# Value transposes moved from the projections' PSUM bank to the two Gram banks, with new instruction orders

### Which function is being tuned?

```python
qkv = x @ W_qkv.T;  z = x @ W_z.T;  a = x @ W_a.T;  b = x @ W_b.T
mixed = silu(causal_conv4(qkv, conv_w))          # 4 taps along the sequence
q, k, v = split(mixed)                           # 16 key heads, 32 value heads, 128 wide
q, k = l2norm(q) * 128 ** -0.5, l2norm(k)
g, beta = -exp(A_log) * softplus(a + dt_bias), sigmoid(b)
for t in range(128):                             # state: [16 x 32, 128, 128]
    state = state * exp(g[t])
    delta = (v[t] - k[t] @ state) * beta[t]
    state = state + outer(k[t], delta)
    o[t] = q[t] @ state
o = rms_norm(o) * norm_w * silu(z)
x = layernorm(x + o @ W_out.T)
# then cross attention and feed-forward, untouched but for waits at their start
```

### What was edited?

Four transposes of a v tile now write to gram_k (first value head) or gram_q (second) instead of vz_bank, and ScalarE scales them out of there. The next step's z waits for the second convolution of v, and no longer for the scaled values. In return the Gram products wait until the values issued ahead of them are scaled, and the transposes wait until the factors of the Gram products issued ahead of them are made. The wait for a stored block moves from the store to the piece that reads it back and to the next block load. All lists are new, the ramp's too, and the ramp begins one step earlier. The lists for VectorE and TensorE, and the rest, cut:

```diff
-LEAD = 14
+LEAD = 15
...
     ORDER = {
-        "pe": [(solve, "last", 0, -1), (solve, "upd5", 0, 0), (vz, "v", 1, 0), (output, "ot", 1, -2), (solve, "pair", 0, 0),
-               (kq, "qq", 0, 8), (kq, "gram", 0, 8), (output, "oo", 0, -2), (vz, "turn", 0, 0), (output, "oo", 1, -2),
-               (solve, "u", 0, -1), (kq, "turn", 0, 8), (vz, "turn", 1, 0), (solve, "u", 1, -1), (kq, "proj", 0, 9),
-               (vz, "z", 0, 1), (output, "o", 0, -1), (vz, "v", 0, 1), (output, "o", 1, -1), (kq, "proj", 1, 9),
-               (solve, "z5", 0, 1), (vz, "z", 1, 1), (output, "ot", 0, -1)],
+        "pe": [(kq, "gram", 0, 7), (kq, "qq", 0, 7), (solve, "upd5", 0, -1), (output, "ot", 0, -3), (kq, "turn", 0, 7),
+               (solve, "pair", 0, -1), (output, "ot", 1, -3), (vz, "z", 1, -1), (kq, "proj", 0, 8), (output, "oo", 0, -3),
+               (output, "oo", 1, -3), (solve, "last", 0, -2), (vz, "v", 1, -1), (solve, "u", 0, -2), (solve, "u", 1, -2),
+               (vz, "turn", 0, -1), (output, "o", 0, -2), (kq, "proj", 1, 8), (vz, "z", 0, 0), (vz, "turn", 1, -1),
+               (output, "o", 1, -2), (vz, "v", 0, 0), (solve, "z5", 0, 0)],
...
+        "dve": [(kq, "factors", 3, 7), (kq, "conv", (0, 3), 8), (vz, "conv", (1, 1), -1), (vz, "conv", (1, 2), -1),
+                (vz, "conv", (1, 3), -1), (solve, "upd5", 1, -1), (output, "var", 0, -2), (solve, "upd5", 2, -1),
+                (kq, "conv", (1, 1), 8), (kq, "conv", (1, 2), 8), (kq, "conv", (1, 3), 8), (kq, "scan", 0, 8),
+                (output, "var", 1, -2), (vz, "conv", (0, 1), 0), (vz, "conv", (0, 2), 0), (kq, "diag", 0, 8),
+                (solve, "upd5", 0, 0), (kq, "norm", 0, 8), (vz, "conv", (0, 3), 0), (kq, "inverse", 0, 8),
+                (output, "gate", 0, -2), (kq, "qq", 0, 8), (kq, "coef", 0, 8), (output, "gate", 1, -2), (kq, "minus", 0, 8),
+                (solve, "upd6", 0, -1), (kq, "factors", 0, 8), (kq, "factors", 1, 8), (kq, "factors", 2, 8),
+                (kq, "conv", (0, 1), 9), (output, "add", 0, -2), (output, "add", 1, -2), (kq, "conv", (0, 2), 9)],
...
         def block_load(g, t, arg):
             if t == 0:
                 sp_.wait_ge(spilled, (g + 1) * (PER_G * SPILLS))
+                if not first(g):
+                    sp_.wait_ge(x_stored, g * 32)
...
-                sp_.wait_ge(x_stored, (g + 1) * 32)
 
         def prefetch(g, t, arg):
             n, par = g * PER_G + t, t % 2
+            sp_.wait_ge(x_stored, (g + 1) * 32)
...
         def gram(g, t, arg):
...
+            if issued["turn"] > 0:
+                pe.wait_ge(v_scaled, issued["turn"])
+            issued["gram"] += 1
...
         def z_piece(g, t, w):
             n = g * PER_G + t
             if w == 0:
                 if not first(n):
-                    pe.wait_ge(v_scaled, n * 2)
+                    pe.wait_ge(v_conv, n * 2)
...
         def turn(g, t, h):
-            n = g * PER_G + t
-            if h == 0:
-                pe.wait_ge(v_conv, n * 2 + 2)
+
+            n = g * PER_G + t
+            pe.wait_ge(v_silu, n * 2 + (h + 1))
+            if n > 0:
+                pe.wait_ge(v_scaled, n * 2 + (h - 1))
+            if issued["gram"] > 0:
+                pe.wait_ge(factors_done, issued["gram"] * 4)
             else:
-                pe.wait_ge(v_scaled, n * 2 + 1)
-            pe.wait_ge(v_silu, n * 2 + (h + 1))
+                pe.wait_ge(gates_v, 2)
             for b in range(TB):
-                last = nc.tensor.transpose(vz_bank[:, b * P:(b + 1) * P], vT[:, h, b * P:(b + 1) * P], ident[:, 0:P])
-            last.then_inc(vz_proj, 1)
+                last = nc.tensor.transpose(gram_banks[h][:, b * P:(b + 1) * P], vT[:, h, b * P:(b + 1) * P], ident[:, 0:P])
+            last.then_inc(v_turned, 1)
+            issued["turn"] += 1
```

More of the change, by code:

```diff
@@ L71, in delta_attention @@
     kq_bank, vz_bank = bank[0], bank[1]
-    gram_k, gram_q = bank[2], bank[3]
+    gram_k, gram_q = gram_banks = bank[2], bank[3]
     bank_a, bank_b = bank[4:6], bank[6:8]
@@ L134, in delta_attention @@
     x_rounded, x_split = sem("x_rounded"), sem("x_split")
-    kq_rounded, kq_split = sem("kq_rounded"), sem("kq_split")
-    vz_rounded, vz_split = sem("vz_rounded"), sem("vz_split")
-    wo_rounded, wo_split = sem("wo_rounded"), sem("wo_split")
+    rounded, kq_split = sem("rounded"), sem("kq_split")
+    vz_split = sem("vz_split")
+    wo_split = sem("wo_split")
     dec_loaded, dec_stored = halves("dec_loaded"), sem("dec_stored")
@@ L151, in delta_attention @@
     v_conv, v_silu, z_gated, v_scaled = sem("v_conv"), sem("v_silu"), sem("z_gated"), sem("v_scaled")
+    v_turned = sem("v_turned")
     s_loaded, r_loaded = halves("s_loaded"), halves("r_loaded")
@@ L181, in delta_attention @@
     RAMP = {
[L182 to L210, removed]
+        "pe": [(kq, "qq", 0, 7), (solve, "u", 0, -3), (output, "oo", 1, -3), (output, "o", 0, -2), (vz, "turn", 0, -1),
+               (vz, "v", 1, -2), (vz, "z", 0, -1), (output, "o", 1, -2), (kq, "turn", 0, 7), (vz, "v", 0, -1),
+               (output, "ot", 0, -2), (output, "ot", 1, -2), (solve, "upd5", 0, -1), (solve, "z5", 0, 0),
+               (solve, "u", 1, -3), (vz, "z", 1, -1), (output, "oo", 0, -2), (kq, "proj", 0, 8), (vz, "turn", 1, -1),
+               (kq, "proj", 1, 8), (kq, "gram", 0, 8), (gates, "turn", 0, 11), (solve, "last", 0, -2),
+               (solve, "pair", 0, 0)],
@@ new lines, in delta_attention @@
+        "act": [(kq, "tap", 1, 9), (vz, "tap", 1, 0), (vz, "scale", 0, 0), (output, "square", 1, -1),
+                (solve, "prefetch", 0, 2), (vz, "silu", 1, 0), (kq, "silu", 0, 9), (output, "scale", 0, -1),
+                (vz, "z", 0, 1), (kq, "silu", 1, 9), (gates, "decay", 0, 11), (solve, "u", 0, -1), (output, "scale", 1, -1),
+                (gates, "copy", 0, 11), (gates, "exp", 0, 15), (vz, "tap", 0, 1), (vz, "scale", 1, 0),
+                (output, "round", 0, -1), (output, "round", 1, -1), (kq, "square", 0, 9), (solve, "z5", 0, 1),
+                (solve, "z5", 1, 1), (kq, "rows", 0, 9), (solve, "u", 1, -1), (vz, "silu", 0, 1), (elim, "turn", 0, 4),
+                (kq, "tap", 0, 10), (vz, "z", 1, 1), (solve, "z6", 0, -2), (output, "square", 0, 0),
+                (solve, "readout", 0, -1)],
@@ new lines, in delta_attention @@
+        "dve": [(gates, "first", 0, 14), (solve, "upd6", 0, 0), (vz, "conv", (0, 1), -1), (output, "var", 0, -2),
+                (kq, "conv", (1, 3), 8), (vz, "conv", (0, 2), -1), (vz, "conv", (0, 3), -1), (gates, "one", 0, 16),
+                (gates, "softplus", 0, 16), (output, "var", 1, -2), (kq, "scan", 0, 8), (vz, "conv", (1, 1), -1),
+                (kq, "diag", 0, 8), (output, "gate", 0, -2), (solve, "upd5", 0, 0), (output, "gate", 1, -2),
+                (kq, "norm", 0, 8), (kq, "inverse", 0, 8), (kq, "coef", 0, 8), (kq, "qq", 0, 8), (kq, "minus", 0, 8),
+                (kq, "factors", 0, 8), (gates, "beta", 0, 15), (vz, "conv", (1, 2), -1), (kq, "factors", 1, 8),
+                (gates, "read", 0, 18), (solve, "upd5", 1, 0), (vz, "conv", (1, 3), -1), (kq, "factors", 2, 8),
+                (kq, "factors", 3, 8), (kq, "conv", (0, 1), 9), (solve, "upd5", 2, 0), (kq, "conv", (0, 2), 9),
+                (output, "add", 0, -2), (kq, "conv", (0, 3), 9), (kq, "conv", (1, 1), 9), (output, "add", 1, -2),
+                (kq, "conv", (1, 2), 9)],
@@ new lines, in delta_attention @@
+        "pool": [(elim, "rows", 1, 5), (output, "rstd", 1, -1), (elim, "rows", 2, 5), (vz, "split", 0, 0),
+                 (vz, "split", 1, 0), (vz, "split", 2, 0), (elim, "rows", 3, 5), (output, "split", 0, -1),
+                 (output, "split", 1, -1), (output, "split_wo", 0, 0), (output, "rstd", 0, 0), (elim, "rows", 4, 5),
+                 (kq, "split", 0, 9), (kq, "split", 1, 9), (kq, "norm", 0, 10), (vz, "split", 3, 0), (elim, "rows", 0, 6)],
+        "sp": [(elim, "load", 0, 2), (kq, "weights", 0, 6), (solve, "prefetch", 0, -6), (vz, "weights", 0, -23),
+               (kq, "decay", 0, 6), (output, "weights", 0, -3), (elim, "store", 0, 2), (kq, "spill", 0, 6)],
@@ new lines, in delta_attention @@
+        "act": [(kq, "tap", 0, 9), (solve, "prefetch", 0, 2), (solve, "readout", 0, 0), (vz, "tap", 1, 0),
+                (solve, "u", 0, -1), (kq, "silu", 0, 9), (vz, "scale", 0, 0), (output, "square", 0, -1), (kq, "tap", 1, 9),
+                (vz, "silu", 1, 0), (solve, "u", 1, -1), (vz, "z", 0, 1), (vz, "scale", 1, 0), (kq, "silu", 1, 9),
+                (output, "square", 1, -1), (vz, "tap", 0, 1), (solve, "z5", 0, 1), (kq, "square", 0, 9),
+                (solve, "z5", 1, 1), (output, "scale", 0, -1), (kq, "rows", 0, 9), (output, "scale", 1, -1),
+                (output, "round", 0, -1), (output, "round", 1, -1), (solve, "z6", 0, 1), (elim, "turn", 0, 4),
+                (vz, "silu", 0, 1), (vz, "z", 1, 1)],
@@ L237, in delta_attention @@
+        "pool": [(output, "split", 1, -2), (elim, "rows", 0, 4), (vz, "split", 0, 0), (elim, "rows", 1, 4),
```

(81 more changed lines are left out.)

1 line of the change is left out of this document (removed).

### What did one profiled run look like?

The page is one execution under the profiler, slowest core; times in us unless marked ns, Lnnn a source line. Parts: engine busy times, 40 slices in busy tenths (PEclk is TensorE's granted clock), DMA queues, the critical chain, the costliest instruction groups (busy, mean ns, idle before and its releaser), DMA issues.

```text
span 2212.2 us, 51523 instructions
## 1 busy us (share of the span) xinstructions
PE 1938.7 (88%) x18726; PEld 1575.6 (71%) x18726; DVE 1738.2 (79%) x3985; ACT 1480.1 (67%) x3855; POOL 1181.0 (53%) x1828
## 2 busy tenths in 40 slices
PE   5548999999999999999999999998887798999995
PEld 4436887787888788887877888787776555666652
DVE  4779889988988988898898889886443567888863
ACT  3226777677767777777677677767666356888873
POOL 3175676857667585766758576675722212232221
PEclk9679999999999999999999999999999588999986
DMA  4436445454554545455455544544240200000000
GB/s 144 136 116 195 149 123 172 135 168 132 174 159 124 159 148 167 133 167 153 137 152 152 172 132 149 160 133 141 81 121 25 78 2 2 3 5 7 7 11 17
DMA packets 264092, 251.26 MB, mean 114 GB/s; under 512 B 201984, under 2 KB 209552, under 8 KB 263328
## 3 DMA queue, kind: packets, MB, share of 16 engines
q1 hardware_dynamic: 245408, 180.85, 26.0%
q10 hardware_dynamic: 18432, 67.12, 11.1%
HBM read 153.23 MB, written 94.67 MB: 112 GB/s over the span
## 4 chain that ended last, share of the span: by engine, by line
PE 31%; DVE 27%; POOL 25%; issue 8%; ACT 5%; DMA 3%; SPq 2%; DVEq 0%; ACTq 0%; POOLq 0%
POOL outer L413 9%; POOL blk L416 8%; DVE coup_out L937 6%; PE bank L657 6%; DVE read_out L939 5%; DVE conv_kq L860 5%; POOL gated_lo L440 5%; DVE conv_v L860 3%; PE bank L1368 3%; PE bank L1303 3%; PE bank L1383 3%; PE bank L468 3%; PE bank L1340 2%; POOL orstd L421 2%; DVE inv_r L952 2%
## 5 line engine op out<-in xcount | busy, mean ns | idle before, releaser
L413 POOL TENSOR_TENSOR outer<-blk 128x30 f32<-128x30 f32 (+14 forms) x480 | 289.5, 603 | 28.2
L860 DVE SCALAR_TENSOR_TENSOR conv_kq<-bank,taps,conv_kq 128x508 f32<-128x508 f32 (+2 forms) x384 | 282.8, 738 | 17.0 <-ACT conv_kq L699 8.0
L416 POOL TENSOR_TENSOR blk<-blk,outer 128x30 f32<-128x30 f32 (+14 forms) x480 | 274.7, 572 | 37.6
L860 DVE SCALAR_TENSOR_TENSOR conv_v<-bank,taps,conv_v 128x508 f32<-128x508 f32 (+2 forms) x384 | 283.1, 737 | 13.5 <-ACT conv_v L732 8.8
L421 POOL TENSOR_TENSOR orstd<-ovar,minus_half 128x4 f32<-128x4 f32 x128 | 129.1, 1009 | 301.1 <-DVE ovar L966 300.9
L468 PE MATMUL bank<-x_hi,vz_hi 128*128 128x512 f32 x512 | 182.5, 438 | 60.2 <-DVE conv_v L860 54.2
L1617 DVE TENSOR_REDUCE x_nmax<-bank 128x2 f32<-128x512 f32 x256 | 170.7, 682 | 73.4 <-PE bank L1340 71.0
L440 POOL TENSOR_TENSOR gated_lo<-gated,gated_hi 128x512 fp32r<-128x512 f32 x128 | 167.7, 1310 | 99.8 <-ACT gated_hi L784 99.8
L986 DVE TENSOR_TENSOR attn_acc<-bank,attn_acc 128x512 f32<-128x512 f32 x128 | 88.4, 691 | 136.2 <-PE bank L657 135.9
L657 PE MATMUL bank<-wo_hi,gated_hi 128*128 128x256 f32 x512 | 158.0, 309 | 33.3 <-POOL gated_lo L440 33.3
L937 DVE SCALAR_TENSOR_TENSOR coup_out<-bank,ncc,gamma 128x128 f32<-128x128 f32 x512 | 176.2, 344 | 8.9 <-DVE ncc L924 1.7
(11 more groups left out here) (196 smaller groups left out, 5611.1 us busy)
## 6 DMA issues: line engine op xcount, KB each, us to landing
decay_b<-decay_rows SPq DMA_DIRECT2D x64, 512.0 KB, 5.1
coup_spill<-coup_out SPq DMA_DIRECT2D x64, 512.0 KB, 5.0
read_spill<-read_out SPq DMA_DIRECT2D x64, 512.0 KB, 5.9
coup_in<-coup_spill ACTq DMA_DIRECT2D x64, 512.0 KB, 4.3
read_in<-read_spill ACTq DMA_DIRECT2D x64, 512.0 KB, 4.0
head_vz<-in_w_vz SPq DMA_DIRECT2D x16, 512.0 KB, 6.4
w_blocks<-coup_out SPq DMA_DIRECT2D x256, 32.0 KB, 1.7
blk<-w_blocks SPq DMA_DIRECT2D x16, 512.0 KB, 4.7
```

Source lines behind the costliest of these rows:

```text
L413: TT(part, blk[:, 0:r, r:r + 1].broadcast_to([P, r, wide]), blk[:, r:r + 1, r + 1:BLK].broadcast_to([P, r, wide]), ALU.mult).then_inc(e_st ...
L416: TT(blk[:, 0:r, r + 1:BLK], blk[:, 0:r, r + 1:BLK], part, ALU.add).then_inc(e_step, 1)
L860: return STT(acc[:, :, d:P], cur[:, :, 0:P - d], tap[:, 3 - d:4 - d], acc[:, :, d:P], ALU.mult, ALU.add)
```

### How long did it take before?

| what | before |
|---|---|
| median of three runs | 2212.05 us (2211.71 to 2221.36) |
| the profiled execution | 2214.01 us, span in the trace 2212.2 us |
| busy over the span | PE 88%, DVE 79%, ACT 67%, POOL 53% |
| convolution tap on conv_v or conv_kq (L860), mean of one | 737, 738 ns |
| factor tiles coup_out (L937), read_out (L939), mean of one | 344, 342 ns |
| scaling into vals (L744), mean of one | 367 ns, 512 of them |
| first projection matmul (L468, x_hi by vz_hi), mean of one | 438 ns |

### What did the forecast say?

The attention bounds the kernel, with no engine full; lists and banks decide. Of a ceiling of about 110 us over 64 steps, a third, 0.6 us a step or 38 us, was expected: 2174 us, range 2125 to 2222 us.

### Faster or slower?

Run time went down by 2.7%.

The kernel after takes 2151.8 us, median of four runs (2149.57 to 2154.96), against 2211.88 us of the kernel before beside it: a ratio of 0.9732, 95% interval 0.9684 to 0.9779. It is 60 us faster. The profiled execution took 2154.96 us, its span 2153.2 us.

The account below looks back on a forecast made before the run.

Parts of the forecast that it names:

- no engine is full: Attention step of 24.3 us: TensorE idles about 1.8 us and VectorE 2.8 us per step; lists and banks decide what is lost.
- three waits of TensorE: TensorE idle behind the value convolution 27.7 us, the gated split 19.4 us, the squares 17.0 us: 64 us in 900 us.
- the old bank held 6.6 us after the last convolution: Projections' bank, from last value convolution (805.03 us) to second scaling (811.67 us): no projection could enter for 6.6 us.
- a third of the idle time: Expected gain in the attention: a third of TensorE's idle time, 0.6 us a step, 38 us in all.
- a loop through the Gram banks: Gram products, VectorE's diagonal to last factors, transposes, scaling and four handovers: 23.4 to 23.6 us, little under the present step.
- Its first two parts: In the Gram loop: Gram products about 2 us, VectorE's list from diagonal to last factors about 12.5 us.
- A handover: In the Gram loop, one of four handovers, each put at about 0.2 us.
- The stretch from the first to the end of the second transposes: In the Gram loop, first transposes to second, with an output product, key projection and z between: about 7 us.
- The count: Number of attention steps over which the gain per step was summed: 64.
- TensorE's idle time as a ceiling: TensorE's waits in the attention, 1.7 us a step over 64 steps, as the most that can be won: about 110 us.
- The block wait and the ramp: The block store's moved wait lies off the path; the earlier ramp is worth a few us either way.
- The danger named: Gram loop with ordinary VectorE stalls comes to 25 us and sets the step: about 2255 us; slower had chance 0.15.

### Why was the prediction right, and where its sum was off?

The prediction was faster, 2174 us with a range of 2125 to 2222 us; 2151.8 us was measured, a gain of 60 us where 38 us were forecast. The range was wide enough to hold no gain at all, so it is the mechanism that has to be judged.

**The main cause.** Of the gain, 58.0 us lie in 53 of the attention's 64 steps: there a step took 24.33 us before and 23.24 us after. It came with both parts together. The freed bank lets the next z projection stand ahead of the second value transposes in TensorE's list, which the waits of the old bank forbid: there z enters only when both batches of transposed values are scaled out. In its new place z fills the time in which ScalarE makes the input of those transposes. With all of the change kept and only z moved behind them, and its read on ScalarE behind the scaling, TensorE stood 1.47 us a step for that input, a step took 24.21 us and the kernel 2203.7 us: by this test that one place holds 0.97 of the 1.09 us. The lists without the bank were no gain: with the old bank, and z where that bank needs it, the kernel took 2630.0 us, and with lists fitted to the old bank by hand 2242.1 us; that no better fit exists is not shown. The bank without the lists was none: with the old lists and four entries moved the kernel took 2263.2 us, in part for a new wait of 1.1 us a step that the moved scalings made.

**The prediction had it that no engine is full, and that lists and banks decide.** Right. Its three waits of TensorE, behind the value convolution, the gated split and the squares, came to 64 us in 900 us; after, 4.3 us of them are left, two new ones make 5.2 and 4.0 us, and in 11.1 us only a projection's weight loads wait for a convolution.

**It had the old bank held 6.6 us after the last convolution, and z free to start as that ends.** Right, and it is the mechanism. After, the convolution ends at 833.99 us and z begins at 834.05 us, between the two batches of transposes.

**It expected a third of the idle time, since a loop through the Gram banks would come to 23.4 to 23.6 us.** This is the step of the sum that failed, in its size. The loop was Gram products, VectorE's list up to the last factors, the transposes, the scaling, and Gram products again. Its first two parts were near: 2.1 us to the first diagonal (816.68 to 818.77 us), and 12.4 us (818.77 to 831.14 us) where 12.5 was said. A handover, put at 0.2 us, was 0.15 us from the factors to the transposes. The stretch from the first to the end of the second transposes was put at 7 us and measured 5.0 us (831.29 to 836.33 us). Most likely a projection was counted by the lengths of its matmuls, six of about 0.4 us; but they overlap, the six took 1.5 us on TensorE (832.57 to 834.05 us), and two projections lie in that stretch. With the scaling the loop ends at 837.62 us, 20.9 us after it began, and the next Gram products follow at 839.32 us: 1.7 us of slack. So this loop does not hold the step, which went down to 23.24 us, and two thirds of the idle time were won, not one. The count was off the other way: the gain came in 53 steps and not in 64, and the end of the attention behind the last scan gained nothing.

**What holds the step now** is a longer loop: first transposes, TensorE's list by way of the Gram products down to the output's transposes, the gate on VectorE, the factors behind it in VectorE's list, first transposes again. TensorE's work was cut by 8 of its matmuls a step, about 0.95 us, outside of this loop, and the step stayed at 23.25 us on the mean of four. In that kernel the loop closes in 22.63 us in two of each four steps, the length of these steps, and delays inside it add 1.1 and 1.4 us in the two others (it took 2143.8 us in all, and 2146.4 us on the same chip for a kernel without the cut that differs from the one after in a wait of no effect). The loop was read from the chain and not tried: the transposes' wait for the factors can't be taken out without a race, and 0.26 us a step is about what it could give before TensorE's wait for another result of VectorE, the addition into attn_acc, holds the step. Whether VectorE's whole list would set the step at little less is open, as no run takes work from it.

**TensorE's idle time as a ceiling.** The prediction took 110 us, its waits over 64 steps, as what could be won. The sum of waits, 1.7 us a step, was a fair bound here, with 1.09 us won, but the busy share is a poor one. After, TensorE shows 294.6 us busy of 300, and still 0.95 us a step could be taken from it with no change of the step. The Trainium skill states in "Perfetto Trace Analysis", section "Identifying the Most-Contended Engine", that for TensorE the busy share of matmuls is not a good measure of how near a kernel is to its roofline. As one of two measures to use in its place the Trainium skill names there the busy share of weight loads. The cut agrees with the first; of the second the trace shows only the value, 249.3 of those 300 us, 83%.

**The block wait and the ramp.** It had the first off the path and the second worth a few us. With the wait back in the store the kernel took 2146.4 us at 23.23 us a step, so no cost shows. The first scan behind the ramp came 5.2 us earlier; behind the last scan 4.2 us went the other way, 2.7 of them in the cross attention and feed-forward, which took from 483.5 to 505.0 us in three runs with the same code there.

**The danger named,** a Gram loop of 25 us and 2255 us in all, did not come with these lists. With the old lists and the new banks the step was 25.3 us, for a loss of their own.

### What carries over to other kernels?

Where engines walk fixed lists, a buffer's cost may show in no wait at all, since the list was built around it: ask which order the buffer forbids, and which hole that order would fill. A bank and its lists are one change; in the forms tried here, each half alone was slower than the start. To learn whether a busy engine sets the time, take work from it and look at the step, and count a pipelined matmul from start to start.
